# Two blocks of engine programs in place of five in an 8-core RWKV, mixture-of-experts and FP4 kernel

### What does this kernel compute?

```
def _layernorm(x): (x - mean) * rsqrt(var + 1e-5)

# layer 1: token mixing with the token before, 5 projections, a decayed sum over time
g, r, k, v = [(m * x + (1 - m) * roll(x, 1)) @ W.T + bias ...]
acc[t] = exp(-exp(w)) * acc[t-1] + k[t] * v[t]
rw = r * (acc + u * k * v)
x = x + (sigmoid(g) * groupnorm(rw, groups of 8)) @ Wo.T + Wo_b

# layer 2: 8 experts, the best 2 of each token, weights by a thresholded softmax
logits = x @ gate_w.T;  w1, w2, chosen = phi_routing(logits)
x = x + sum over the 2 chosen e of weight_e * ((silu(x @ w1[e].T) * (x @ w3[e].T)) @ w2[e].T)

# layer 3: RWKV-6 attention, 4 heads, keys of 128, values of 32, data-dependent decay
h = h * exp(w[t]) + k[t] v[t];  o[t] = q[t] (h_before + bonus * k[t] v[t])
x = x + (norm(o) * gn_w + gn_b) * silu(g) @ o_W.T

# layer 4: gated feed-forward, inputs and weights quantised to FP4 in blocks of 16
x = x + fp4_linear(silu(fp4_linear(x, w_gate)) * fp4_linear(x, w_up), w_down)
```

### What does the change do?

The kernel has two blocks: the first holds the first layer norm, the first attention and the experts, the second holds the RWKV attention and the feed-forward. Within a block a stage starts by waits on semaphores per sequence: the first norm's last multiplication is called from the attention's VectorE program, sequence by sequence; the router's scores wait on `x_added` for each half; the feed-forward's products wait on `out_step` for each sequence. All stages share one set of eight PSUM banks. The weighted sum of the returned rows and its addition to x stand at the head of the second block, in bank 3 of each sequence, behind four of the matmuls that keep TensorE busy; the wait of TensorE on `scattered` is gone, and `back` and `weight_diag` lie in a tensor that later holds `S`. GpSimd clears the spent semaphores where SyncE did. Five such matmuls follow the first norm in place of three there and two at the head of the attention, and the two at the end of the RWKV attention are gone.

```diff
-        block = ctx.enter_context(nc.Block())        # in each of the five stages
+            with nc.Block() as block:
+                with ExitStack() as mix_ctx:
+                    norm = layernorm_part(nc, block, mix_ctx, bank, "ln0", x, xn, center, mean, eps, norm_sems, x_ready=x_ready,
...
+                                          warm=5, rest_ready=lambda pe: pe.wait_ge(rest_loaded, 2 * 16),
...
+                    x_added = mix_attention_part(nc, block, mix_ctx, bank, spent, x, xn, norm, norm_sems[-1], l0, l0_constants, gcenter, group,
...
+                back_loaded = moe_part(nc, block, bank, moe_sems, x, x_added, center, gate_c, eps, eye, ones, moe_w, moe_loaded, route, route_table,
...
+        with nc.Block() as block:
+            out_step = rwkv_part(nc, block, quad, rwkv_sems, x, center, mean, eye, eps, l1, masks, l1_loaded, l1_weights, moe_sems,
+                                          back, weight_diag, back_loaded, shared)
...
+            fp4_ffn_part(nc, block, bank, ffn_sems, x, out_step, center, eps, eye, w_in, w_down, out, stored)
...
 # first norm and first attention
-            for u in range(U):
-                dve.wait_ge(rstd_ready, first + u + 1)
-                nc.vector.tensor_tensor(seq(xn, u), centered[u][:], rstd[:, u, :], ALU.mult).then_inc(normed, 1)
+    def norm(dve, u):
+
+        dve.wait_ge(rstd_ready, u + 1)
+        nc.vector.tensor_tensor(seq(xn, u), centered[u], rstd[:, u, :], ALU.mult).then_inc(normed, 1)
...
-            keep_warm(nc, bank[1][3][:], xn[:, 0:N], 2)
...
+        for u in range(U):
+            norm(dve, u)
+            dve.wait_ge(normed, u + 1)
+            xs = seq(xn, u)
+            TT(diff[:, u, 1:N], xs[:, 1:N], xs[:, 0:N - 1], ALU.subtract).then_inc(diff_ready, 1)
...
 # experts: head and tail
             for half in range(2):
+                pe.wait_ge(x_added, half + 1)
                 for g in range(half * SUB, (half + 1) * SUB):
                     last = mm(scores[:, g, :], x[:, g * P:(g + 1) * P], gate_c[:], start=True, stop=True)
...
-            for u in range(SEQS):
-                dve.wait_ge(back_turned, u + 1)
-                xs = x[:, u * N:(u + 1) * N]
-                TT(xs, b1[u][:], xs, ALU.add)
...
-            keep_warm(nc, b1[0][:], x[:, 0:N], 2)
-            pe.wait_ge(scattered, 16 * BLOCKS)
-            keep_warm(nc, b1[0][:], x[:, 0:N], 4)
-            pe.wait_ge(weigh_ready, WEIGHED)
-            for u in range(SEQS):
-                pe.wait_ge(back_loaded[u], 32)
-                for t in range(SUB):
-                    for k in range(2):
-                        last = mm(b1[u][:, t * P:(t + 1) * P], back[:, k, u * SUB + t, :], weight_diag[:, k, u * SUB + t, :], start=(k == 0), stop=(k == 1))
-                last.then_inc(back_turned, 1)
+            keep_warm(nc, b1[0], x[:, 0:N], 2)
...
 # RWKV attention: head and tail
+            def weighted_sum(u):
+
+                pe.wait_ge(back_loaded[u], 32)
+                for t in range(SUB):
+                    for k in range(2):
+                        last = mm(bank[u][3][:, t * P:(t + 1) * P], back[:, k, u * SUB + t, :], weight_diag[:, k, u * SUB + t, :],
+                                  start=(k == 0), stop=(k == 1))
+                last.then_inc(back_turned, 1)
...
+                    pe.wait_ge(back_added, u + 1)
                     mm(B[0], center, x[:, u * N:(u + 1) * N], start=True, stop=True).then_inc(centered_ready[u], 1)
...
+            keep_warm(nc, bank[0][2], x[:, 0:N], 4)
+            for u in range(U):
+                weighted_sum(u)
             in_order(front_products, range(FRONT_STEPS))
...
-            keep_warm(nc, bank[0][2], g[:, 0, :], 2)
...
+            def add_back(u):
+
+                xs = x[:, u * N:(u + 1) * N]
+                dve.wait_ge(back_turned, u + 1)
+                TT(xs, bank[u][3], xs, ALU.add).then_inc(back_added, 1)
...
-                    TT(xs, o[:, u, :], xs, ALU.add)
+                    TT(xs, o[:, u, :], xs, ALU.add).then_inc(out_step[u], 1)
...
 # feed-forward: head
             for u in range(U):
+                pe.wait_ge(x_added[u], X_FINAL)
                 for b in (2, 3):
                     for t in range(SUB):
                         last = mm(bank[u][b][:, t * P:(t + 1) * P], seq(u)[:, t * P:(t + 1) * P], center, start=True, stop=True)
```

More of the change, by code:

```diff
@@ L117, in nothing, with layernorm_part @@
     pass
-def layernorm_phase(nc, name, x, xn, center, mean, eps, sems, done, x_ready=nothing, eps_ready=nothing, before={}, between=nothing,
-                    rest_ready=nothing, warm=0):
+def layernorm_part(nc, block, ctx, bank, name, x, xn, center, mean, eps, sems, x_ready=nothing, eps_ready=nothing, before={}, between=nothing,
+                   rest_ready=nothing, warm=0):
     U = SEQS
[L125 to L133, removed]
-        block = ctx.enter_context(nc.Block())
[L136 to L147, removed]
-            for u in range(U):
[L149 to L175, removed]
-                dve.wait_ge(rstd_ready, first + u + 1)
-                nc.vector.tensor_tensor(seq(xn, u), centered[u][:], rstd[:, u, :], ALU.mult).then_inc(normed, 1)
@@ new lines, in layernorm_part, with _ @@
+    sb = lambda s, shape: ctx.enter_context(nc.sbuf_tensor(f"{name}_{s}", shape, F32))
+    centered, var, spare = [bank[u][3] for u in range(U)], [bank[u][2] for u in range(U)], bank[1][1]
+    square, rstd = sb("square", [P, U, N]), sb("rstd", [P, U, N])
+    centered_ready, square_ready, var_ready, log_ready, rstd_ready, normed = sems
+    seq = lambda t, u: t[:, u * N:(u + 1) * N]
+    @block.sync
+    def _(sp):
+        before.get("sync", nothing)(sp)
+    @block.gpsimd
+    def _(pool):
+        before.get("gpsimd", nothing)(pool)
@@ new lines, in _ @@
+    @block.tensor
+    def _(pe):
+        if "tensor" in before:
+            before["tensor"](pe, spare)
+        for u in range(U):
+            x_ready(pe, u)
+            nc.tensor.matmul(centered[u], center, seq(x, u), start=True, stop=True).then_inc(centered_ready, 1)
+        for u in range(U):
+            pe.wait_ge(square_ready, u + 1)
+            nc.tensor.matmul(var[u], mean, square[:, u, :], start=True, stop=True).then_inc(var_ready, 1)
+        rest_ready(pe)
+        keep_warm(nc, spare, square[:, 0, :], warm)
@@ new lines, in _ @@
+    @block.scalar
+    def _(act):
+        nc.scalar.preload_act_table_set(LN_EXP)
+        before.get("scalar", nothing)(act)
+        for u in range(U):
+            act.wait_ge(centered_ready, u + 1)
+            nc.scalar.activation(square[:, u, :], centered[u], ACT.Square).then_inc(square_ready, 1)
+        between(act)
+        eps_ready(act)
+        for u in range(U):
+            act.wait_ge(var_ready, u + 1)
+            nc.scalar.activation(rstd[:, u, :], var[u], ACT.Ln, bias=eps[:, 0:1]).then_inc(log_ready, 1)
+            act.wait_ge(log_ready, u + 1)
+            nc.scalar.activation(rstd[:, u, :], rstd[:, u, :], ACT.Exp, scale=-0.5).then_inc(rstd_ready, 1)
@@ L180, with _ @@
+    @block.vector
+    def _(dve):
+        before.get("vector", nothing)(dve)
+    def norm(dve, u):
+        dve.wait_ge(rstd_ready, u + 1)
+        nc.vector.tensor_tensor(seq(xn, u), centered[u], rstd[:, u, :], ALU.mult).then_inc(normed, 1)
+    return norm
 ON_ACT = 5
@@ L308, in set_constants @@
                 nc.gpsimd.memset(eps[:], EPS).then_inc(constants_set, 1)
[L310 to L314, removed]
@@ new lines, in mix_attention_part @@
+    diff, mix = sb("diff", [P, U, N]), sb("mix", [P, U, 4, N])
+    k, th, rw, acc = (sb(s, [P, U, N]) for s in ("k", "th", "rw", "acc"))
+    square, rstd, o = (mix[:, :, j, :] for j in range(3))
+    diff_ready, mixed = sem("diff"), sem("mixed")
+    projected = {s: sem(f"proj_{s}") for s in names}
+    k_ready, th_ready, kv_ready, acc_ready, wkv_ready = sem("k"), sem("th"), sem("kv"), sem("acc"), sem("wkv")
+    rw_ready, centered_ready, square_ready, var_ready = sem("rw"), sem("centered"), sem("square"), sem("var")
@@ new lines, in mix_attention_part, with _ @@
+    log_ready, rstd_ready, gate_ready, o_ready = sem("log"), sem("rstd"), sem("gate"), sem("o")
+    out_ready, x_added, gate_centered = sem("out"), sem("x_added"), sem("gate_centered")
+    seq = lambda t, u: t[:, u * N:(u + 1) * N]
+    @block.sync
+    def _(sp):
+        sp.wait_ge(normed, U)
+        load_later(sp)
+    @block.tensor
+    def _(pe):
+        for j, s in enumerate(names):
+            for u in range(U):
+                pe.wait_ge(mixed, j * U + u + 1)
+                nc.tensor.matmul(bank[u][j], W[:, j, :], mix[:, u, j, :], start=True,
+                                 stop=True).then_inc(projected[s], 1)
+        pe.wait_ge(th_ready, 1)
+        pe.wait_ge(route_loaded, 32)
+        nc.tensor.matmul(bank[0][2][:, 0:E], center, route[:, 0:E], start=True, stop=True).then_inc(gate_centered, 1)
+        pe.wait_ge(k_ready, U)
+        for ready in (acc_ready, wkv_ready):
```

(88 more changed lines are left out.)

187 lines of the change are left out of this document (46 added, 141 removed).

### Where does the old version spend its time?

The page is one execution under the profiler, slowest core; times in us unless marked ns, Lnnn a source line. Parts: engine busy times, 40 slices in busy tenths (PEclk is TensorE's granted clock), DMA queues, the critical chain, the costliest instruction groups (busy, mean ns, idle before and its releaser), DMA issues. The chain is left out here.

```text
span 265.0 us, 5603 instructions; the slowest of 8 cores (257.0 to 265.0 us)
## 1 busy us (share of the span) xinstructions
PE 237.0 (89%) x2225; PEld 175.8 (66%) x2225; DVE 180.8 (68%) x307; ACT 121.8 (46%) x271; POOL 85.0 (32%) x91
## 2 busy tenths in 40 slices
PE   7897989689999998899879999998999999787585
PEld 2343376478999988899453247895979856544463
DVE  0399557824948786693023699789999735889992
ACT  2544508013442415333208289943997354645331
POOL 2000000373867776664100057994000300002200
PEclk9999965959999999999999999999999999999689
DMA  6999902411111111110330000000000000000011
GB/s 127 308 304 334 271 19 65 107 50 30 42 40 43 40 53 40 32 40 31 92 89 1 0 0 2 0 5 2 2 2 5 2 2 5 0 0 0 0 42 40
DMA packets 8986, 15.02 MB, mean 57 GB/s; under 512 B 1472, under 2 KB 6560, under 8 KB 8960
## 3 DMA queue, kind: packets, MB, share of 16 engines
q1 hardware_dynamic: 6432, 11.12, 14.5%
q0 software_dynamic: 1472, 3.02, 3.7%
q10 hardware_dynamic: 1056, 0.52, 0.7%
HBM read 12.10 MB, written 2.56 MB: 55 GB/s over the span
## 5 line engine op out<-in xcount | busy, mean ns | idle before, releaser
L609 POOL DMA_INDIRECT moe_picked<-moe_rows_dram,moe_token x23 | 25.4, 1106 | 54.3 <-DVE moe_token L699 48.3
L623 POOL DMA_INDIRECT moe_back_dram<-moe_y_rows,moe_dest x23 | 26.5, 1152 | 19.1 <-ACT moe_y_rows L881 15.4
L740 DVE TENSOR_TENSOR moe_h<-moe_b,moe_silu 128x512 f32<-128x512 f32 x23 | 15.8, 687 | 23.7 <-PE moe_b L809 11.9
L801 PE MATMUL moe_b<-moe_picked_t,moe_staged 128*128 128x128 f32 x184 | 26.3, 286 | 2.3 <-issue 2.3
L801 PEld LDWEIGHTS moe_b<-moe_picked_t,moe_staged 128*128 128x128 f32 x184 | 24.2, 202 | 2.7 <-issue 2.5
L1203 PEld LDWEIGHTS l1a_quad<-l1a_q_pair,l1a_k_pair 128*64 128x64 f32 x768 | 22.9, 138 | 4.3 <-issue 2.6
L818 PE MATMUL moe_y<-moe_staged_down,moe_h 128*128 128x128 f32 x184 | 24.7, 276 | 0.8 <-issue 0.8
L809 PE MATMUL moe_b<-moe_picked_t,moe_staged 128*128 128x128 f32 x184 | 25.2, 281 | 0.0
L1203 PE MATMUL l1a_quad<-l1a_q_pair,l1a_k_pair 128*64 128x32 f32 (+1 forms) x768 | 23.6, 223 | 0.7 <-ACT l1a_ranks L1421 0.7
L818 PEld LDWEIGHTS moe_y<-moe_staged_down,moe_h 128*128 128x128 f32 x184 | 22.5, 192 | 1.3 <-issue 0.7
L809 PEld LDWEIGHTS moe_b<-moe_picked_t,moe_staged 128*128 128x128 f32 x184 | 23.2, 198 | 0.0
(11 more groups left out here) (279 smaller groups left out, 483.3 us busy)
## 6 DMA issues: line engine op xcount, KB each, us to landing
moe_weights<-in_moe_weights SPq DMA_DIRECT2D x8, 768.0 KB, 14.6
l_wide<-in_l_wide SPq DMA_DIRECT2D x1, 856.5 KB, 19.0
x<-in_x SPq DMA_DIRECT2D x2, 256.0 KB, 4.6
moe_rows_dram<-moe_rows SPq DMA_DIRECT2D x2, 256.0 KB, 2.4
moe_back<-moe_back_dram SPq DMA_DIRECT2D x2, 256.0 KB, 4.2
moe_back<-moe_back_dram ACTq DMA_DIRECT2D x2, 256.0 KB, 4.9
out_x<-x SPq DMA_DIRECT2D x4, 128.0 KB, 1.8
moe_picked<-moe_rows_dram,moe_token POOLq DMA_INDIRECT x23
```

Source lines behind the costliest of these rows:

```text
L609: pool.indirect_dma_start(out=picked[:, b, :], out_offset=None, in_=rows_dram, in_offset=bass.IndirectOffsetOnAxis(ap=token[:, b:b + 1], a ...
L623: pool.indirect_dma_start(out=back_dram, out_offset=bass.IndirectOffsetOnAxis(ap=dest[:, b:b + 1], axis=0), in_=y_rows[:, b, :], in_offset ...
L740: TT(h[:, b % DEEP, :], b3[b % 2][:], silu[:, b % 2, :], ALU.mult).then_inc(h_ready, 1)
L801: last = mm(b1[q % 2][:, c * P:(c + 1) * P], staged[:, q % DEEP, SILU_W + c * P:SILU_W + (c + 1) * P], picked_t[:, q % DEEP, :], start=Tru ...
```

### How fast was the old version?

| | us |
|---|---|
| median of 3 runs | 268.09 (266.43 to 268.55) |
| profiled execution, its own time | 266.82 |
| span of its slowest core, core 3 | 265.0 |
| spans of the 8 cores | 257.0 to 265.0 |
| mean granted TensorE clock, core 3 | 0.954 |
| busy on core 3: TensorE matmul | 237.0 (89%) |
| busy on core 3: VectorE | 180.8 (68%) |
| busy on core 3: ScalarE | 121.8 (46%) |
| busy on core 3: GpSimd | 85.0 (32%) |

### What happened to the run time?

Faster: a run takes 1.0% less time than it did.

| | before | after |
|---|---|---|
| median, us | 268.36 (22 runs) | 265.38 (22 runs) |
| ratio after to before | | 0.9898, 95% interval 0.9869 to 0.9927 |
| profiled execution, its own time | 266.82 | 264.38 |
| spans of the 8 cores | 257.0 to 265.0 | 257.8 to 262.6 |

In some executions of either kernel the cores of one die run on a lower clock and take longer; the ratio leaves these out, the medians do not. The kernel is 1.0% faster, 2.7 us by the ratio. From here on, stages are compared core by core, since the slowest core is not the same one (core 3 before, core 1 after). The table has the median over the 8 cores, in us, of the time between seven points that both traces have; "expected" is what the terms of the prediction come to.

What follows compares the result with a forecast made beforehand. The prediction took TensorE and VectorE, handing work to each other and standing still at the handovers, to bound the kernel. Gains of 0.7 + 1.5 + 1.5 + 0.3 = 4.0 of 268.1 gave 264.1 us, range 261.9 to 267.2.

Steps and rivals of the forecast that it cites:

- First norm to first attention: Between VectorE's first norm and the first difference, 0.87 us of idling closes sequence by sequence; 0.7 us taken as gain.
- First attention to routing: Half the router's scores run behind the first addition, so they end near 35.7 instead of 37.29; 1.5 us saved.
- RWKV attention to feed-forward: The feed-forward's row products waited after the first addition; the first quantisation can start 1.5 us earlier.
- The meeting that stays: Moved behind the issue of the loads; fillers then sum follow, sum ends near 138.5, centring at once; gains 0.3 us.
- the rivals: Follow-up rivals: loads' issue holds the meeting; new place neutral, gain lost later; filler alone delays the sum.
- The strongest way to end slower: TensorE idles over 2 us at the new meeting, clock 1.2 GHz, filler and sum double: about 272; slower by over 1%: 0.07.

### Why was the prediction right in its direction and too high in its gain?

The main cause: the change takes three meetings of all engines out of the path, worth 4.9 us (with the weighted sum of the returned rows alone put back to its old place the kernel took 263.29 us, ratio 0.9818 to the one before, interval 0.9761 to 0.9874). It gives 2.3 us of it back at the meeting that stays, because this meeting now waits for GpSimd, TensorE stands still for it, and TensorE's clock falls behind the pause. What is left is the measured 2.7 us, a ratio of 0.9898.

**First norm to first attention, 0.7 us forecast: right.** From the first norm to the second addition it went from 22.6 to 21.8 us on all cores. VectorE's first difference starts 0.73 us after the first norm, not 2.25.

**First attention to routing, 1.5 us forecast for running half of the router's scores behind the first addition: the mechanism right, its size 0.4 us too high, and a larger term left out.** The median from the second addition to the tokens fell from 15.6 to 13.1 us, by 2.5. On the three cores whose clock had held up through the scores before, the gain is 1.1 us, the overlap alone. The forecast had counted half of the scores at 1.3 us from a core on which all 16 passes took 2.61 us; at full clock they take 1.92. On the other five cores the gain is 1.6 to 2.9 us, since in the kernel before TensorE's granted clock fell to 0.5 (1.2 GHz) in or just behind the scores, after 1.1 us of standing still at the meeting. The prediction did not price this, so the stretch gained more than forecast for a reason that was not in the sum. The reason was tested: with only this handover undone, TensorE waited 0.84 us, and the stretch took 14.0 us on three cores and 15.0 to 15.9 on five, against 13.1.

**RWKV attention to feed-forward, 1.5 us forecast: right at its place, 0.25 us too high at the end.** The row products start 0.7 us after the start of the first addition, not 2.3, and VectorE's first step on them 1.55 us earlier. From its second step to the end of the kernel the lead is 1.25 us.

**The meeting that stays, a gain of 0.3 us forecast: this step failed; it lost 2.25 us.** The prediction had the second block begin at once when the loads are issued. What it missed is the engine that nobody waited for before. GpSimd closes its block 3.83 us after the instruction that issues its last scatter has ended, in every kernel measured; before, that was hidden behind the round trip of the returned rows. The trace of the kernel before has this closing in its records, so it could have been read there. Now it ends last, and the meeting goes on 0.04 us after it. TensorE, all its work done, stands still for 3.16 us. Its clock falls to 1.2 GHz, the four filler matmuls take 5.4 to 6.7 us in place of 3.7, and the sum starts 2.2 to 5.6 us after the rows of the first sequence have come. Three runs bear this out against the rivals. With the loads of the returned rows issued only behind the meeting, TensorE waited the same 3.16 us, so their issue does not hold it. With GpSimd's last scatters sent early, it waited 0.45 to 0.54 us and the fillers took 3.67. With only the fillers moved ahead of the meeting, so that TensorE is busy through GpSimd's closing, the kernel took 263.72 us (ratio 0.9801, 0.9762 to 0.984), and the time from the issue of the loads to the centring product was 9.05 us where the kernel before has 9.45 and the changed one 11.7. The 0.4 us below the kernel before are near the 0.3 that was forecast for the new place of the sum, and within what cores differ by.

The lower clock is the larger part of the loss and the late filler the smaller one. In the kernel with the routing's handover undone two cores had the same pause of 3.2 us at this meeting, but their clock stayed up: the fillers took 3.67 us, and on the one whose loads were issued as usual the centring product came 10.0 us after them (9.4 on the other), against 11.5 to 13.1 on the six cores whose clock fell. Without any fillers that time was 10.85 us (median), since the passes of the sum then ran on the lower clock.

**The strongest way to end slower** was named rightly as a mechanism, TensorE idling at the new meeting and a clock at 1.2 GHz for the filler and the sum. Its pause of over 2 us was right (3.16); its price was not. It had the filler and the sum take twice their time, but the clock came back before the sum, which took 3.73 us, and the fillers took 5.4 to 6.7. So it cost 2.3 us and not 8. It was taken as the rival, not as the likeliest case, with no price for the meeting; in the kernel before, the first instruction behind a meeting came 0.3 to 0.5 us after the last one ahead of it, and GpSimd closed last at none of the four.

**What stays open.** From the centring product to the first output addition the kernel is 0.3 us slower in the median, less than the 0.65 us by which the cores of the kernel before differ there; no run was made for that. Nor does any show why the second step of the feed-forward keeps only 1.25 us of the 1.55. What brings the clock down in one execution and not in the next is open too: behind the same 3.16 to 3.25 us it fell on 22 of 24 cores. And no run shows what GpSimd does in its 3.83 us; behind a memset or an elementwise instruction it closes in 0.05 to 0.07 us, so the time goes with the scatters. The Trainium skill, page "DMA: Bandwidth & Descriptors", section "SWDGE vs HWDGE vs iDMA", says that the descriptors of transfers issued from GpSimd, indirect ones among them, are computed in software on its own processor; no run here ties the closing time to it.

### To carry to other kernels

Before a meeting of all engines is moved, look up for each engine when it can close, also for those that have long been off the critical path: one that has just sent indirect transfers may need some us (3.83 here). Filler that keeps TensorE's clock up belongs ahead of such a meeting, where the pause is, not behind it, where it runs on the lower clock and delays the work that it was to speed up. And a handover that ends a pause of TensorE of even 1 us can be worth more than the pause (1.6 to 2.9 us on five of eight cores here), where the clock falls behind it and is paid for in the stage that follows.

### What did the runs show of the hardware that was not expected?

- GpSimd's closing instruction ends 3.83 us after the end of the instruction that issues its last indirect scatter, the same to 0.01 us on 63 of the 64 cores in the traces of eight kernels (3.92 us on the other), and 0.05 to 0.07 us after a memset or an elementwise instruction.
- The wait at a meeting is put down to TensorE's sequencer in the timeline, whichever engine closed last; only the records of the closing instructions tell.
- Behind a pause of TensorE of 0.84 to 1.11 us ahead of the scores (16 passes of 8 columns), the clock fell within 3 us on 10 of 16 cores, in two kernels; without the pause on 3 of 48.
- The same pause of 3.16 to 3.25 us at the meeting brought the clock down on 22 of 24 cores and left it up on two, in the same execution as six of the others.
